# Attention scores and their maxima on pairs of 64-row tiles of TensorE, with the maxima put into the query operand by DMA

### Which function is being tuned?

```python
x = x + attention(layernorm(x), W_Q, W_K, W_V, W_O)
#   scores = rope(Q) @ rope(K).T / sqrt(8); causal; softmax; @ V; @ W_O.T
x = x + moe(layernorm(x), ...)
#   scores = softmax(x @ router_w.T + bias); top 4, renormalised
#   out = sum over the 4 of weight * down(silu(gate(x)) * up(x)) + shared expert (512 wide)
```

### Which lines change?

- Two heads instead of four share an operand: a block is 64 queries x 2 heads, and the upper and lower 64 rows (two heads each) are used by matmuls of their own, into two neighbouring banks. One max step has two matmuls of 512 columns, one score unit (256 keys now) four of 256 columns.
- One operand `qbd` serves the max pass and the scores. Its row for the maximum is zero in the max pass; VectorE transposes the maxima (32x32 blocks), a DMA writes them to memory and two read them back into that row.
- The causal mask of a last chunk is added by two more matmuls (`shade`) where it was added by VectorE; all reductions are plain ones over 2 x 512.
- An exponential covers two banks (1,024 columns), the operation of GpSimd on the diagonal likewise.
- Squares and their sums come from ScalarE with an accumulator, four per chunk; the variance matmuls are gone. Queries now pass 64 at a time in the max pass, so 40 max steps stand where 80 stood, and 48 score units where 96 stood.
- Some evacuations move from ScalarE to VectorE and back; five of nine expert loads are issued between the phases; the orders of all engines are new.

```diff
-QB = 32
+PAIR = 2
+HQ = P // PAIR
+SEE = HQ * NCORES
...
-NPROB = 16
+NPROB = 8
-SPIN = {("K", 0): 3, ("dev", 1): 2}
+SPIN = {("dev", 1): 10, ("K", 0): 2}
...
 # TensorE
-                last = mm(bank("max", q)[:, 0:w], qmax[:, f % 2, t].rearrange("p h i -> p (h i)"), kst[:, g, c * CW:c * CW + w])
+                o = both_banks("max", q)
+                for r in range(PAIR):
+                    last = mm(o[:, r], qbd[halves(r), f % QBUF, t].rearrange("p h i -> p (h i)"), kst[halves(r), g, c * CW:(c + 1) * CW], stop=not last_chunk)
+                if last_chunk:
+                    for r in range(PAIR):
+                        last = mm(o[:, r], shade[halves(r), CW:], shade[halves(r), 0:CW], start=False)
...
-                c = min(col0(u), P - WIDE // HG)
-                mm(bank("scores", u).rearrange("p (h q) -> p h q", h=HG)[:, :, c:], kst[:, g, j * P:(j + 1) * P],
-                   qsc[:, f % 2, :, c:]).then_inc(s["ring_pe"], 1)
+                c = min(seen(u), P - LEAST_Q)
+                for i in range(PAIR):
+                    for r in range(PAIR):
+                        last = mm(o[:, r, i, BPA - 1, :, c - HQ:] if c else o[:, r, i].rearrange("p t h i -> p (t h i)"),
+                               kst[halves(r), g, (j + i) * P:(j + i + 1) * P],
+                               qbd[halves(r), f % QBUF, BPA - 1, :, c - HQ:] if c else qbd[halves(r), f % QBUF].rearrange("p t h i -> p (t h i)"))
...
-            def queries_with_max(f):          # three matmuls into bank "m", four copies by ScalarE
-            def variances(n):                 # mm(..., square, mean_of)
...
 # VectorE
-                    dve.tensor_tensor_reduce(masked[:, k % 2, 0:w], bank("max", q)[:, 0:w], mask[:, CW - w:], 1.0, LEAST, ALU.add, ALU.max, found)
-                    dve.tensor_reduce(found, bank("max", q)[:, 0:w], AX, ALU.max)
+                dve.tensor_reduce(pmax[:, f % 2, :, t, c], both_banks("max", q), AX, ALU.max)
...
+                dve.transpose(mturned[:, f % 2], mhl[:, f % 2]).then_inc(s["mt_dve"], 1)
...
 # the loading engine, per phase
+                sp.dma_start(maxima[f % 2], mturned[:, f % 2]).then_inc(s["mt_out"], 16)
+                sp.wait_ge(s["mt_out"], 16 * (f + 1))
+                for t in range(BPA):
+                    sp.dma_start(qbd[3 * DK:P:ROWS, f % QBUF, t]..., maxima[f % 2]...[t:2 * HG:BPA]).then_inc(m_in_s[f % 2], 16)
...
 # ScalarE
-                act.activation(square[:, n % 2, 0:w], bank("dev", n)[:, 0:w], ACT.Square)
+                for t in range(CT):
+                    act.activation(square[:, t * P:(t + 1) * P], bank("dev", n)[:, t * P:(t + 1) * P], ACT.Square, scale=D ** -0.5,
+                                   accum_out=meansq[:, TILE0[n] + t:TILE0[n] + t + 1])
```

More of the change, by code:

```diff
@@ L61 @@
 KEYS = [NT // NA * (a + 1) for a in range(NA)]
-BPA = NQB // NA
-UNITS = [(f, j) for f, (a, g) in enumerate(PHASES) for j in range(KEYS[a])]
+BPA = P // HQ
+UNITS = [(f, j) for f, (a, g) in enumerate(PHASES) for j in range(0, KEYS[a], PAIR)]
 NU = len(UNITS)
-START = [sum(KEYS[a] for a, _ in PHASES[:f]) for f in range(len(PHASES) + 1)]
+START = [sum(KEYS[a] // PAIR for a, _ in PHASES[:f]) for f in range(len(PHASES) + 1)]
 DIAG = [u for u, (f, j) in enumerate(UNITS) if j * STEP >= P * PHASES[f][0]]
@@ L72 @@
     for _t in range(BPA):
-        _n = SEE * (BPA * _a + _t + 1)
-        for _c in range(-(-_n // CW)):
-            MAXES.append((_f, _t, _c, min(CW, _n - CW * _c), CW * (_c + 1) >= _n))
+        for _c in range(BPA * _a + _t + 1):
+            MAXES.append((_f, _t, _c, _c == BPA * _a + _t))
 FIRST_USE = {}
-for _q, (_f, _, _c, _, _) in enumerate(MAXES):
+for _q, (_f, _, _c, _) in enumerate(MAXES):
     FIRST_USE.setdefault((_c, PHASES[_f][1]), _q)
-LAST_CHUNKS = [q for q, m in enumerate(MAXES) if m[4]]
 MAX_END = [sum(m[0] <= f for m in MAXES) for f in range(len(PHASES))]
-NPROB = 16
+NPROB = 8
 RING = 7
 WARM = 12
-SPIN = {("K", 0): 3, ("dev", 1): 2}
+SPIN = {("dev", 1): 10, ("K", 0): 2}
 STATED = 1
-OVER_XT = NPROB - 1 - (OWN + S - 1) // (HG * P)
+OVER_XT = NPROB - 1 - (OWN + S - 1) // (PAIR * HG * P)
 ROUTE = 14
@@ L113 @@
 SUM_DVE = 3
-SPREAD_DVE = (0, 1)
 NLOAD = 9
+FIRST_LOADS = 4
 XL = NX // NLOAD
@@ L118 @@
 LAST_KEYS = [START[NG + 1 + ((b + 1) * WSIZE - 1) // S] - 1 for b in range(OVER)]
-COPY_ON = (["dve"] * 6 + ["pool"] * 10, ["act"] * 6 + ["dve"] * 6 + ["pool"] * 4)
-SIDE = dict(x2T=("act", "act"), rpT=("dve", "act"), wT=("dve", "act"), overw=("dve", "act"), gather=("dve", "act"), turned=("dve", "act"),
-            Y=("dve", "act"))
 def reads_of(task):
-    return dict(K=3, V=CT, m=HG).get(task[0], 1)
+    return dict(K=3, V=CT, dev=CT).get(task[0], 1)
+PAIRED = ("max", "scores")
 IN_ACC = ("av", "sdown", "combine")
@@ L129 @@
 PE_ORDER = """
[L130 to L149, removed]
@@ L150 @@
-gather:1,1@5 number:1@0 gu:1,0@2 gu:1,1@5 down:0,5@0 gu:1,2@1 gu:1,3@2 hT:1,0@3 sdown wT:1@6 over:1@0 hT:1,1@1 part:4@6 part:5@4 gather:1,2@0
-overw:1@5 turned:1,0@2 hT:1,2@3 turned:1,1@1 hT:1,3@0 down:1,0@6 gu:1,4@2 down:1,1@6 down:1,2@1 gu:1,5@3 down:1,3@0 combine:0 hT:1,4@6 hT:1,5@5
-combine:1 turned:1,2@1 combine:2 combine:3 down:1,4@6 down:1,5@0 combine:4 combine:5
+center@6 dev:1@0 K:0@6 dev:2@1 K:1@2 K:2@0 dev:3@1 V:1@6 dev:4@3 rows:0,0@1 rows:0,1@2 rows:0,2@4 rows:0,3@5 V:2@1 rows:1,0@6 rows:1,1@0 rows:1,2@2
@@ new lines @@
+max:0@4 rows:1,3@6 rows:2,0@0 max:1@2 max:2@4 max:3@2 max:4@0 rows:2,1@6 K:3@4 V:3@5 max:5@2 K:4@6 V:4@5 max:6@0 rows:2,2@4 max:7@2 scores:0@4 max:8@0
+scores:1@2 rows:2,3@4 rows:3,0@5 scores:2@0 scores:3@2 rows:3,1@4 max:9@0 scores:4@2 max:10@4 av:0 scores:5@2 max:11@0 av:1 scores:6@4 scores:7@2
+rows:3,2@6 max:12@0 scores:8@4 max:13@2 rows:3,3@6 max:14@0 scores:9@4 rows:4,0@6 max:15@2 max:16@4 scores:10@0 av:2 scores:11@0 max:17@2 av:3
+max:18@0 scores:12@4 out:0@6 av:4 out:1@2 max:19@4 av:5 scores:13@0 max:20@2 rows:4,1@6 scores:14@4 max:21@0 scores:15@4 max:22@2 rows:4,2@6
@@ new lines @@
+rows:4,3@4 max:23@0 max:24@2 out:2@6 scores:16@4 max:25@0 av:6 av:7 max:26@2 scores:17@4 scores:18@0 out:3@6 max:27@4 scores:19@2 aT:0@6 max:28@0
+scores:20@2 y:0@6 scores:21@4 max:29@0 scores:22@2 av:8 max:30@4 max:31@2 scores:23@0 av:9 scores:24@0 max:32@4 x2T:0@6 scores:25@2 lg:0@6 scores:26@0
+scores:27@4 max:33@2 av:10 scores:28@0 max:34@4 scores:29@2 sgate:0@6 count:0@0 rank:0@1 max:35@4 scores:30@0 scores:31@2 av:11 max:36@0 max:37@2
+scores:32@4 av:12 av:13 scores:33@0 max:38@2 scores:34@4 sup:0@6 gather:0,0@0 before:0@1 max:39@2 scores:35@4 gu:0,0@6 scores:36@0 scores:37@2 av:14
@@ new lines @@
+gu:0,1@4 av:15 scores:38@0 scores:39@2 number:0@6 hT:0,0@5 hT:0,1@4 out:4@6 gather:0,1@0 out:5@1 rpT:0@5 part:6@6 scores:40@0 scores:41@4 scores:42@2
+gu:0,2@6 down:0,0@0 av:16 scores:43@0 scores:44@2 scores:45@4 av:17 gu:0,3@6 av:18 scores:46@0 scores:47@2 turned:0,0@4 over:0@5 out:6@0 wT:0@1 av:19
+av:20 down:0,1@2 out:7@0 gather:0,2@3 overw:0@1 turned:0,1@0 aT:1@4 hT:0,2@1 part:0@2 y:1@3 down:0,2@1 gu:0,4@6 gu:0,5@0 x2T:1@3 part:1@4 hT:0,3@2
+lg:1@3 sgate:1@5 down:0,3@6 hT:0,4@1 rank:1@4 part:2@2 count:1@6 part:3@3 sup:1@0 before:1@6 turned:0,2@1 gather:1,0@2 rpT:1@6 gather:1,1@4 hT:0,5@1
@@ L153 @@
+number:1@3 down:0,4@5 gu:1,0@2 gu:1,1@1 gu:1,2@3 down:0,5@6 gu:1,3@1 hT:1,0@6 wT:1@2 part:4@4 hT:1,1@0 over:1@6 part:5@3 sdown turned:1,0@6
+gather:1,2@0 overw:1@1 turned:1,1@2 hT:1,2@6 hT:1,3@0 down:1,0@1 down:1,1@4 gu:1,4@5 down:1,2@6 gu:1,5@0 down:1,3@2 hT:1,4@1 combine:0 combine:1
+turned:1,2@0 combine:2 hT:1,5@6 combine:3 down:1,4@1 down:1,5@6 combine:4 combine:5
 """
 ACT_ORDER = """
-center dev:1 hi:0 dev:2 const dev:3 rows:0,0 hi:1 rows:0,1 dev:4 rows:0,2 hi:2 rows:0,3 rows:1,0 rows:1,1 rows:1,2 rows:1,3 rows:2,0 V:1 rows:2,1 hi:3
@@ L156 @@
[L156 to L159, removed]
@@ L172 @@
-max:57 y:0 max:58 stats2:0 max:59 max:60 max:61 norm2:0 max:62 max:63 max:64 max:65 max:66 max:67 route:0,0 route:0,1 whole:6,0 route:0,2 whole:6,1
-max:68 route:0,3 max:69 route:0,4 max:70 max:71 route:0,5 whole:6,2 rp:0 shalf:0 fixed:0,0 shidden:0 max:72 cover:0,0 max:73 cover:0,1 fixed:0,1
-max:74 x2l:0 cover:0,2 max:75 cover:0,3 route:0,6 max:76 gather:0,0 max:77 inverse:4 out:4 cover:0,4 cover:0,5 route:0,7 route:0,8 max:78 number:0
-max:79 route:0,9 gather:0,1 whole:7,0 route:0,10 whole:7,1 route:0,11 whole:7,2 route:0,12 cover:0,6 half:0,0 hidden:0,0 half:0,1 route:0,13
@@ L180 @@
-add:3 hidden:1,0 route:1,10 turned:0,2 route:1,11 Y:0,4 route:1,12 route:1,13 Y:0,5 cover:1,6 hidden:1,1 hidden:1,2 copy:1,8 loose:1 copy:1,9
-hidden:1,3 hT:1,0 hT:1,1 copy:1,10 add:4 hT:1,2 copy:1,11 hidden:1,4 hT:1,3 hidden:1,5 hT:1,4 hT:1,5 add:5 end
+stats:0 var:1 rope:0 sum:0 var:2 rope:1 sum:1 rope:2 var:3 sum:2 rows:0,1 rows:0,2 rows:0,3 rows:1,0 rows:1,2 max:0 max:1 max:2 whole:0,0 whole:0,1
+max:3 whole:0,2 var:4 mt:0 rope:3 max:4 max:5 whole:1,0 whole:1,1 whole:1,2 mt:1 max:6 max:7 max:8 whole:2,0 whole:2,1 whole:2,2 rows:3,0 mt:2 rope:4
@@ new lines @@
```

(144 more changed lines are left out.)

207 lines of the change are left out of this document (93 added, 114 removed).

### What did one profiled run look like?

One profiled execution on the slowest core, in us unless ns is written; L12 is line 12 of the kernel. 1 busy time (PEld: TensorE's weight loads), 2 busy tenths in 40 slices (PEclk: granted clock), 3 DMA queues, 4 the chain that ended last, 5 costly groups with the idle time before them and its releaser, 6 DMA issues.

```text
span 137.6 us, 4765 instructions; the slowest of 8 cores (134.5 to 137.6 us)
## 1 busy us (share of the span) xinstructions
PE 129.2 (94%) x1759; PEld 106.8 (78%) x1759; DVE 102.5 (75%) x318; ACT 88.3 (64%) x229; POOL 61.0 (44%) x133
## 2 busy tenths in 40 slices
PE   5679998969999999999999999999999999999993
PEld 5468777958979888888789887777887887577782
DVE  5203665999999999999999998583359898695520
ACT  3111658967999999977769593887821336556351
POOL 7511799861888529115403601291285130175000
PEclk9977999999999999999999999999999999999999
DMA  4999999994000000000000000000000000000000
GB/s 119 170 281 330 325 325 345 351 347 156 2 7 0 0 5 5 0 0 7 2 5 0 5 0 0 5 0 5 0 5 7 2 5 0 0 7 0 0 24 19
DMA packets 3190, 9.85 MB, mean 72 GB/s; under 512 B 352, under 2 KB 1376, under 8 KB 3168
## 3 DMA queue, kind: packets, MB, share of 16 engines
q1 hardware_dynamic: 3024, 9.43, 22.0%
q10 hardware_dynamic: 144, 0.13, 0.3%
HBM read 9.43 MB, written 0.13 MB: 69 GB/s over the span
## 4 chain that ended last, share of the span: by engine, by line
PE 78%; DVE 7%; DMA 4%; issue 4%; POOL 2%; ACT 2%; DVEq 1%; SPq 1%; POOLq 0%
PE ring L754 54%; PE acc L754 14%; DMA xT<-xT_in 4%; PE ring L814 4%; PE ring L1012 2%; POOL rstd L504 2%; PE ring L968 2%; DVE t L1095 1%; DVEq L395 1%; DVE roped L1103 1%; DVE sg L1343 1%; ACT prek L639 1%; PE ring L880 1%; DVE t L1093 1%; DVE Y L1316 1%
## 5 line engine op out<-in xcount | busy, mean ns | idle before, releaser
L663 ACT ACTIVATE prob<-ring 128x512 f32<-128x512 f32 (+3 forms) x96 | 40.3, 477 | 6.5 <-PE ring L754 5.6
L1120 DVE TENSOR_REDUCE pmax<-ring 128x1 f32<-128x512 f32 x48 | 31.8, 683 | 1.0 <-PE ring L754 0.7
L754 PE MATMUL ring<-qsc,kst 128*128 128x512 f32 (+3 forms) x96 | 29.5, 367 | 0.0
L754 PE MATMUL ring<-kst,qmax 128*128 128x512 f32 (+1 forms) x80 | 26.9, 393 | 0.5 <-ACT kst L645 0.5
L568 POOL TENSOR_SCALAR_AFFINE_SELECT prob<-prob 128x64 f32<-128x64 f32 x64 | 16.6, 281 | 20.4 <-ACT prob L663 19.9
L754 PEld LDWEIGHTS ring<-qsc,kst 128*128 128x128 f32 x96 | 16.7, 189 | 3.1 <-issue 1.1
L754 PE MATMUL acc<-prob,vext 128*9 128x128 f32 (+7 forms) x768 | 17.6, 242 | 0.0
L1117 DVE CUSTOM_DVE_ANT_0 masked<-ring,two 128x256 f32<-128x256 f32 (+1 forms) x32 | 17.4, 549 | 0.3
L754 PEld LDWEIGHTS acc<-prob,vext 128*9 128x9 f32 x768 | 15.7, 91 | 2.3 <-issue 1.5
L754 PEld LDWEIGHTS ring<-kst,qmax 128*128 128x128 f32 x80 | 13.9, 189 | 2.3 <-issue 0.7
L504 POOL TENSOR_TENSOR rstd<-veps,mhalf 128x4 f32<-128x4 f32 (+2 forms) x7 | 6.8, 970 | 11.4 <-DVE veps L1078 6.6
(11 more groups left out here) (179 smaller groups left out, 243.0 us busy)
## 6 DMA issues: line engine op xcount, KB each, us to landing
ew<-ew_in SPq DMA_DIRECT2D x9, 768.0 KB, 15.4
xT<-xT_in SPq DMA_DIRECT2D x4, 256.0 KB, 7.7
two<-two_in SPq DMA_DIRECT2D x1, 432.0 KB, 8.6
...
xq<-xq_in ACTq DMA_DIRECT2D x1, 128.0 KB, 3.1
xT<-xT_in SPq DMA_DIRECT2D x1, 128.0 KB, 3.0
```

The lines of the kernel that those rows point to most:

```text
L663: act.activation(prob[:, u % NPROB, :, col0(u):], scores[:, :, col0(u):], ACT.Exp, scale=SCALE).then_inc(read_sem("scores", u), 1)
L754: return nc.tensor.matmul(o, a, b, start=start, stop=stop, skip_group_check=True)
L1120: dve.tensor_reduce(found, bank("max", q)[:, 0:w], AX, ALU.max).then_inc(read_sem("max", q), 1)
```

### What were the times without the change?

| | us |
|---|---|
| median of 3 runs | 140.1 (139.5 to 141.52) |
| the profiled execution, its own time | 139.38 |
| its span on the slowest core | 137.6 (134.5 to 137.6 over the cores) |
| TensorE matmul / weight load, busy | 129.2 / 106.8 |
| VectorE busy | 102.5 |
| ScalarE busy | 88.3 |
| GpSimd busy | 61.0 |

### Faster or slower?

New time over old: 1.034, so slower.

The changed kernel takes 144.3 us (median of 6 runs; before, beside it, 139.8). The ratio is 1.034, interval 1.027 to 1.041: slower by 3.4%, where 4.6% faster was forecast. The profiled execution took 143.8 us; its two dies differ by over 1% in span and clock, so what follows compares cores one by one, each with its own clock.

The account below looks back on a forecast made before the run. TensorE and VectorE were taken to limit the kernel together from about 22 to 85 us, VectorE setting the pace after the change. Savings of about 2, 3.5 and about 1 us: 140.1 - 6.5 gives 133.6 us, range 127.5 to 140.5.

Parts of the forecast that it names:

- Near 28 us off TensorE: TensorE's attention work: score columns halved 15 us, max pass about 8, query-operand and variance matmuls about 5 less.
- 3.5 us that TensorE was to give back: TensorE's work behind VectorE's stretch up to 85 us: 3.5 us of the forecast saving.
- VectorE sets the pace, and gets almost nothing: Up to 85 us VectorE limits the kernel; its reductions take 48 us against 49, plus eight transposes and six evacuations.
- only its idle time can go: VectorE's stretch up to 85 us can shorten only by VectorE's idle time, about 2 us.
- The start: The kernel's start, without the variance matmuls: about 1 us saved.
- The trip: The maxima's way through memory, some 3 us each way, taken as covered in most phases.
- Covered in most phases: Claim that the maxima's trip through memory, some 3 us each way, is hidden in most phases.
- The rival named: Shared bank pairs: a 1.2 us VectorE read or late trip stops TensorE; VectorE 80% busy, 146 us; slower by over 2%: 0.16.

### Why was the prediction wrong?

**The main cause.** The change leaves TensorE idle in spells between 30 and 65 us, where it was full from 34 us on before, and on most cores its granted clock then falls to half. Two waits do it: the maxima's trip through memory, which queues behind the expert loads that now lie between the phases, and a block of TensorE's own instructions that arrives late behind such a load. Cores that kept their clock ended at 136 us, those at 0.964 at 141 to 142, in one run. With the maxima not read back the kernel took 141.1 us instead of 144.3; with all loads first as well 140.4, which can't be told from the kernel before (ratio 1.011, 0.994 to 1.028); its slowest cores still waited for a queued write of maxima. The waits and the clock make about half of the 10.7 us between forecast and result. The other half is that the gain itself was not there: at full clock and without these waits the cores average 134.6 us against 135.5 before, 0.9 us shorter where 6.5 were forecast.

**"Near 28 us off TensorE" failed; this is the term that was mis-sized.** The prediction took a step's cost as columns over rate and halved it. Row tiles do overlap: two matmuls start within 4 ns of each other. But a max step fell only from 0.46 us to 0.41, and a score unit from 0.46 to 0.36, as the first pair of a step starts together with its own weight load (in a score unit it lasts 381 ns against 275 for the second pair). The mask takes two more matmuls in 16 of the 40 steps (6.4 to 6.9 us busy), and products with V rose from 768 to 960 matmuls (17.6 us to 19.0 on a core at full clock), as those that straddle 64 queries are cut in two. On one core at full clock, with all loads first and the maxima not read back, TensorE's busy time from the first max matmul to the last product with V was 77.4 us against 78.1 before: 0.7 us, not 28. Of the 3.5 us that TensorE was to give back behind the last reduction 0.9 came (18.1 to 17.2 us). The Trainium skill, page "TensorE: Matmul & The Clock Gate", Part 3, gives 3.07 times for four row tiles ("Measured speedup vs the span model"). With two tiles the steps here gained 1.12 and 1.28 times. The Trainium skill, same page, says that weight loads overlap with running matmuls only in another row group ("The mechanism"). The traces differ: in the kernel before a load over all 128 rows started at 64.23 us, together with a matmul over all rows, and 0.23 us ahead of the matmul that it served.

**"VectorE sets the pace, and gets almost nothing" held in its size; "only its idle time can go", 2 us, failed.** 48 us were forecast for the reductions; they took 47.4, against 31.8 for the plain ones before and 17.4 for the masked ones, and all of VectorE 103.8 against 102.5. But its idle time grew: in that same comparison the stretch up to the last reduction took 63.9 us against 61.4, with VectorE busy 60.7 against 59.6, so it idled 3.2 us where it had idled 1.8. The start gave 1.8 us where 1 was forecast.

**The trip was put at nothing, and that failed.** "Covered in most phases" held by count, as TensorE waited for it in two of eight, 1.2 to 1.9 us in all. Alone, the write took 1.5 us, half of the 3 forecast. What was left out is what lies in the queue ahead of it: 3.7 and 4.7 us for the write of the second and third phase on the slowest core, 9.2 us with all loads first. What one such wait does then was left out too: with the read left out the kernel took 141.1 us instead of 144.3, about 2 of the 3.4%. The price of queueing went by the bytes issued ahead, not by the 16 KB sent.

**The clock was not in the sum.** The two stretches of the kernel before that the prediction went by showed full clock, and it has no term for a clock that falls. With the maxima not read back, one core that idled only 0.15 us near 60 us ended at 134.0 us; seven that idled 1.2 to 2.0 us had half the clock after it and ended at 136.7 to 138.4.

**The rival named** had two branches: a VectorE read of 1.2 us or a late trip stops TensorE, VectorE falls to 80% busy, 146 us. The late trip is part of what happened, and the time came near (144.3). The read of a pair of banks was small: with nothing late, TensorE waited at most 0.4 us at a time for it. VectorE's busy share from 22 to 85 us fell to 86% on the slowest core and 93% on one at full clock. The instructions that arrive late were in no branch.

What stays open: whether more of the gain could be had with the trips on a queue of their own, why the first weight load of a step isn't issued ahead, and whether repeated matmuls by themselves keep the clock up. No run here tells.
